# Expert rows gathered eight tiles ahead at every slot, drains at other slots, and another split of the first warm-up transposes

### What does this kernel compute?

```python
x = x + xattn(layernorm(x), ctx, ctx, mask, Wq, bq, Wk, bk, Wv, bv, Wo, bo)   # x (8,256,256), ctx (8,120,256), 16 heads of 64
h = layernorm(x).reshape(-1, 256)                                            # 2048 tokens
probs = softmax(h @ Wg); vals, idx = top_k(probs, 2)                         # 8 experts
weights = vals / (sum(vals) + 1e-9)
y_e = silu(h @ W1[e] + b1[e]) @ W2[e] + b2[e]                                # 256 -> 1024 -> 256
shared = silu(h @ Ws1 + bs1) @ Ws2 + bs2
x = x + sum_over_chosen(weight_e * y_e) + 0.1 * shared
```

### What does the change do?

After a slot GpSimd gathers the tiles that lie eight ahead of that slot's own tiles, in place of those that reuse the buffers of the slot before. Eight gathers, not fifteen, are issued before the first add, and the wait for the shared expert ahead of the ninth is gone. The 15 buffers stay. The drains come after slots 5, 11 and 17. At the start ten warm-up transposes, not sixteen, stand ahead of the turn of the context, and fourteen, not eight, behind it.

```diff
                 pool.wait_ge(s["sorted_s"], 1)
-                for q in range(XU):
-                    if q == AHEAD:
-                        pool.wait_ge(s["hp"], G * NF)
+                for q in range(AHEAD):
                     gather(q)
...
-                    if n % 7 == 6:
+                    if n % 6 == 5:
 
                         nc.gpsimd.drain()
 
-                    for q in range(XU, NBLK):
-                        if SLOT_OF[q - XU] == n - 1:
-                            gather(q)
+                    for q in range(TILE0[n] + AHEAD, min(TILE0[n + 1] + AHEAD, NBLK)):
+                        gather(q)
...
                 pe.wait_ge(s["const"], 2)
-                warm(16)
+                warm(10)
                 turn_context(0)
-                warm(8)
+                warm(14)
                 turn_rows(0)
```

### What does the profiler show before the change?

How to read it: one execution, slowest core, us unless ns; L and a number is a source line. 1 busy time by engine, 2 the same in 40 slices (tenths; PEclk the granted TensorE clock), 3 DMA queues, 4 the chain that set the end, 5 groups by cost and what they waited for, 6 DMA issues and landing times.

```text
span 622.1 us, 13320 instructions
## 1 busy us (share of the span) xinstructions
PE 603.8 (97%) x4711; PEld 536.0 (86%) x4711; DVE 362.9 (58%) x740; ACT 371.5 (60%) x1036; POOL 324.4 (52%) x347
## 2 busy tenths in 40 slices
PE   6999999999999999999999999999999999999996
PEld 5876797779776787678988999999999999999996
DVE  5576617772577437675798444656464646464632
ACT  3778608771578428856354465848484848484741
POOL 4877527874479629745170531147443655452443
PEclk9999999999999999999999999999999999999998
DMA  9401352356234453300224449896979797979341
GB/s 290 142 2 52 136 159 99 103 165 191 96 130 136 153 187 116 103 21 0 89 87 170 139 136 289 327 365 178 332 215 358 195 360 207 330 233 311 81 136 19
DMA packets 57583, 106.35 MB, mean 171 GB/s; under 512 B 8174, under 2 KB 30735, under 8 KB 55599
## 3 DMA queue, kind: packets, MB, share of 16 engines
q1 hardware_dynamic: 42094, 63.44, 31.6%
q10 hardware_dynamic: 7840, 32.30, 13.8%
q0 software_dynamic: 7584, 9.76, 7.9%
HBM read 80.24 MB, written 26.16 MB: 171 GB/s over the span
## 4 chain that ended last, share of the span: by engine, by line
PE 73%; ACT 9%; DVE 7%; POOL 6%; issue 4%; DMA 1%; POOLq 0%; ACTq 0%; DVEq 0%
ACT pr L1110 6%; PE bank_s L304 4%; PE bank_t L306 4%; PE bank_t L305 4%; PE bank_t L304 4%; PE bank_s L305 4%; PE bank_s L306 4%; PE bank_s L1604 4%; PE bank_q L304 4%; PE bank_q L306 4%; PE bank_q L305 4%; PE bank_m L304 4%; PE bank_m L305 4%; PE bank_m L306 4%; PE bank_k L305 3%
## 5 line engine op out<-in xcount | busy, mean ns | idle before, releaser
L1110 ACT ACTIVATE pr<-bank_s,nmax 128x120 f32<-128x120 f32 x256 | 88.2, 370 | 42.8 <-DVE nmax L677 42.4
L489 POOL TENSOR_TENSOR pr<-pr,rsum 128x480 f32<-128x480 f32 x64 | 62.6, 987 | 62.0 <-DVE rsum L681 61.6
L1011 DVE TENSOR_TENSOR hh_lo<-hbT,hh_hi 128x512 fp32r<-128x512 f32 x78 | 53.8, 692 | 68.6 <-ACT hh_hi L1240 60.1
L1237 ACT ACTIVATE hbT<-bank_s,b_col 128x256 f32<-128x256 f32 (+1 forms) x120 | 42.5, 420 | 67.9 <-PE bank_s L306 26.4
L576 POOL DMA_INDIRECT xs<-rows_d,sorted_i x39 | 45.6, 1170 | 64.7 <-issue 32.5
L601 POOL DMA_INDIRECT out_dram<-yw,xs x39 | 66.4, 1703 | 9.8 <-POOL nop L600 7.3
L600 POOL TENSOR_TENSOR nop<-nop 128x1 f32<-128x1 f32 x39 | 18.0, 463 | 98.8 <-issue 55.4
L1110 ACT ACTIVATION_READ_ACCUMULATOR pr<-bank_s,nmax 128x1 f32 x256 | 55.3, 216 | 0.0
L1240 ACT ACTIVATE hh_hi<-hbT 128x512 fp32r<-128x512 f32 x78 | 49.3, 632 | 2.5
L1089 ACT ACTIVATE qh<-bank_q,bias_t 128x512 f32<-128x512 f32 x32 | 22.6, 705 | 44.1 <-PE bank_q L306 41.5
L677 DVE TENSOR_REDUCE nmax<-bank_s 128x4 f32<-128x480 f32 x64 | 38.9, 650 | 6.5 <-PE bank_s L1363 5.8
(11 more groups left out here) (370 smaller groups left out, 2145.6 us busy)
## 6 DMA issues: line engine op xcount, KB each, us to landing
praw<-in_L_ffn_W SPq DMA_DIRECT2D x32, 256.0 KB, 2.8
w2s<-zg_hi SPq DMA_DIRECT2D x32, 256.0 KB, 3.5
w2s<-zg_lo SPq DMA_DIRECT2D x32, 256.0 KB, 3.7
aT_hi<-w2s SPq DMA_DIRECT2D x32, 256.0 KB
aT_lo<-w2s SPq DMA_DIRECT2D x32, 256.0 KB
w2n_hi<-w2s ACTq DMA_DIRECT2D x6, 1024.0 KB
w2n_lo<-w2s ACTq DMA_DIRECT2D x6, 1024.0 KB
wq_raw<-in_L_ffn_W ACTq DMA_DIRECT2D x5, 1024.0 KB
```

Of the source, the lines that this page charges most:

```text
L489: nc.gpsimd.tensor_tensor(pt, pt, rsum[:, n % 2, h, :].rearrange("p (t a) -> p t a", a=1).broadcast_to([P, GT, SK]), ALU.mult).then_inc(s[ ...
L1011: nc.vector.tensor_tensor(hh_lo[:, n % 2, u, :], hbT[:, i % 4, :], hh_hi[:, n % 2, u, :].bitcast(F32), ALU.subtract).then_inc(s["hh_lo_s"], 1)
L1110: last = nc.scalar.activation(pr[:, n % 2, h, t, :], bank_s[h][:, t * SK:(t + 1) * SK], ACT.Exp, bias=nmax[st], accum_out=ssum[st])
```

### How fast was the old version?

| what | value |
|---|---|
| median of 3 runs | 624.13 us |
| the profiled execution | 624.13 us, its span 622.1 us |
| TensorE busy over the span | 603.8 us (97%) |
| TensorE busy, 420 to 440 us | 19.82 of 20 us |
| TensorE busy, 540 to 580 us | 39.80 of 40 us |
| TensorE busy, 600 to 622 us | 16.20 of 22 us |
| GpSimd busy, 540 to 580 us | 15.05 of 40 us |
| granted clock, every stretch looked at up to 600 us | 1.00 |
| DMA share, 405 to 420 us | 1.05 |
| gather of one tile, GpSimd time, 39 of them | 942 / 1015 / 2007 ns (least, median, most) |
| gather, from issue to landing | 3.0 / 4.0 / 7.4 us (least, median, most) |
| add of one tile, GpSimd time, 39 of them | 1555 / 1583 / 2609 ns |

### Faster or slower?

New time over old: 1.0135, so slower.

The changed kernel takes 633.19 us, the median of six runs (630.41 to 639.87), against 624.01 us (623.41 to 625.68) for the kernel before. The ratio is 1.0135, its 95% interval 1.0105 to 1.0164: 1.35% slower, about 8.4 us. The prediction was 627.5 us, range 623.8 to 631.5. The ratio leaves out one slow run of the changed kernel (639.87), which the median contains. The profiled execution took 632.74 us, its span is 630.7 us, 8.6 us above the span before.

The account below looks back on a forecast made before the run. The prediction took TensorE to bound the expert phase. Two stalls of about 2 us gave 4 us, less 0.6 for luckier landings and nothing for the warm-up, against 624.2 us without stalls: 627.5 us, range 623.8 to 631.5.

Parts of the forecast that it names:

- TensorE bounds the expert phase, so a shorter lead can only lose there: Expert phase: TensorE is busy 39.80 of 40 us with rows gathered about thirteen tiles ahead, so nothing there can gain.
- The gathers behind the drain after slot 5 start near 468.0 and 469.3 us: GpSimd after slot 5: last add at 455.76, 12.2 us to the first gather; tiles 17 and 18 start near 468.0 and 469.3.
- A gather lands 4.0 us after its issue, by the median of the kernel before: Expert phase: gathers land 4.0 us after starting, so those behind slot 5's drain land at 473.3, TensorE wanting them at 473.40.
- Only the drains threaten the lead: Expert phase: stalls were counted only behind the drains after slots 5 and 11; slot 17's has only the last two tiles behind.
- Tile 20 is 3.1 us late at slot 11: After slot 5's drain: tile 20's gather starts at 484.3, lands at 488.3; TensorE wants it at 485.24, 3.1 us late.
- The drain after slot 11 repeats it: Expert phase: the drain after slot 11 repeats the stall behind slot 5's drain, making two stalls of about 2 us.
- the lucky case: Behind slot 5's drain: with adds landing in 7.3 us, not 9.8, tile 20 would be only 0.6 us late.
- A stall costs its own length: Expert phase: two TensorE stalls of about 2 us were counted as 4 us, less 0.6 for luckier landings.
- The warm-up counts nothing: Kernel start: fourteen transposes end near 9.3 instead of 8.16, some 0.4 us past the rows' first turn, partly hidden; counted as nothing.

### Why was the prediction right in direction and wrong in size?

The main cause: with a lead of eight tiles, some gathers land too late for TensorE's transposes. In the expert phase a gather can take 6 to 9 us from its issue to its landing, where 4.0 was counted on. The four waits for them in the profiled execution are 6.4 us, and two of them are followed by waits of 1.25 and 1.21 us; TensorE is busy for 190.43 of the 200 us from 400 to 600, where it was 198.75. With the old gather schedule put back alone the kernel took 623.46 us, and with a lead of twelve (and the last four of the twelve early gathers held back until the shared expert's first layer is done) 623.55 us, against 633.19 us as changed.

- **TensorE bounds the expert phase, so a shorter lead can only lose there: right.** TensorE's waits were 8.8 us, and the span grew by 8.6.
- **The gathers behind the drain after slot 5 start near 468.0 and 469.3 us: right, by luck.** They started at 468.01 and 469.33. The sum took 12.2 us from the slot's last add to the first gather behind the drain, from an add at 455.76. The add began at 458.76, 3.0 us later, and the gather followed after 9.25.
- **A gather lands 4.0 us after its issue, by the median of the kernel before: wrong, and this is the term that failed.** The four gathers that TensorE waited for took 8.95, 8.0, 5.9 and 6.4 us from issue to use (tiles 8, 18, 20 and 35). The old median was over only five of 39 gathers, 3.0 to 7.4 us, and the 7.4 was already there, for a gather issued at 457.63 us right behind two adds. Part of the delay is the adds: with all 39 left out and everything else kept, the two gathers timed in both kernels landed after 6.3 us and not 8.4, and after 2.8 and not 3.7. The Trainium skill, page "DMA: Bandwidth & Descriptors", section "Queues, rings and completion order", says that a DMA's semaphore increment lands only after every earlier write of that DMA engine, across its queues. By that rule a gather behind adds can't be seen as landed before them; the trace agrees, with the adds ahead of tile 8 landed by 412.42 us and its rows used at 413.40. The adds are not the whole: tile 18 took 8.0 us though all adds ahead of it had landed 1.0 us after its issue, with the DMA share at 0.94 and 1.00 in the 10 us from 470, and with no adds at all two gathers in a stretch of share 1.01 still took 6.0 and 6.3 us. That the weight loads are the rest is likely from this, but no run took them away.
- **Only the drains threaten the lead: wrong.** A drain is an instruction of GpSimd behind which its next gather left only 9.25 us after the last add began. The first wait, 2.19 us and 1.25 behind it, was at slot 4, ahead of every drain, and is 3.4 us that the sum lacked: TensorE wanted those rows 6.8 us after their gather was issued and got them after 8.95. With the drains back at their old slots the kernel took 634.54 us, with the drain behind its slot's gathers 633.69. Neither placement cures it. A drain does add to a short lead: with the drains at their old slots one held the next gather until 548.91 us and TensorE stood still for 5.95.
- **Tile 20 is 3.1 us late at slot 11: near, by luck.** The wait was 2.80 us, out of three terms that were each off. The gather left at 487.58, not 484.3, as from the add ahead to the next ones passed 12.0 us (471.72 to 483.73) and not 9.8, and the add began later too. Its rows came after 5.9 us, not 4.0. And TensorE was itself 5.4 us late by the earlier waits.
- **The drain after slot 11 repeats it: wrong.** No wait followed there in the profiled execution: the next adds came after 7.3 us (534.51 to 541.78), the pace that the prediction had named as the lucky case. The sum thus had two stalls of 2 us where four gather waits and two followers gave 8.8.
- **A stall costs its own length: not always.** With the drains at their old slots the granted clock was 0.50 for the 6 us behind the 5.95 us wait. That is half the work of those 6 us, an estimated 3 us more. In the changed kernel's own profiled execution the clock stayed at 1.00 in the stretches around the 2.19 and 2.80 us waits. Its six runs spread over 9.5 us, those of the kernel before over 2.3; that the clock does this in them as well is likely from the mean clocks of 0.988 to 0.996, but no trace of those runs shows it.
- **The warm-up counts nothing: right in the sum, by a balance that was not seen.** The weight loads of the fourteen transposes took 214 ns each, and the turn of the rows began at 9.21 us and not 8.93. Yet the first scores began 0.64 us sooner, at 14.56. Of this 0.47 us is only the context's data, which came at 5.58 us and not 6.05; over the traces with the new warm-up it came between 5.58 and 6.46. Against the later turn of the rows stands VectorE's scaling of the query bias, which took 0.16 us, where before it ran beside GpSimd's `wv_lo` and took 2.35. The warm-up alone, in the kernel before, took 623.98 us, ratio 0.9995 (0.9985 to 1.0004).

### What carries over to other kernels?

Size a prefetch lead by the slowest landing seen in the stage where the transfers will run, among its adds and loads, not by a median over a few transfers: here the median was 4.0 us over five, the slowest 7.4, and the waits came from 5.9 to 8.95. Count how late every tile may be, not only those at the visible hold-ups: here the first stall came where only two adds stood ahead. Where the matmul engine is the bound, a buffer that is already paid for is worth filling: fifteen buffers were there, and a lead of eight needs at most ten of them, the two of the slot and the eight ahead.

### What did the runs show of the hardware that was not expected?

- How long a gather of one tile takes to land depends on what else moves. Without any add it took 6.0 and 6.3 us at a DMA share of 1.01 and 2.8 us at 0.16; with the adds the same tile that took 6.3 took 8.4. Right behind adds it isn't always late: in the kernel before, one issued at 494.17 us behind two adds landed after 3.0.
- A stop of TensorE can bring its clock down for a while after it: 0.50 for 6 us behind a wait of 5.95, and 0.50 from 414.4 to 420 us behind one of 2.31. Waits of 2.19 and 2.80 in another execution left it at 1.00.
- Four more gathers in a row, at a time when nothing waited for them, went with a wait of 2.33 us of TensorE on ScalarE and 3 us of time (626.52 against 623.55 us). By what path is open.
- At the start an instruction of VectorE that used to begin just behind one of GpSimd now begins just ahead of it, and takes 0.16 us and not 2.35. The rows of the changed kernel, VectorE and GpSimd:

```profile
12.67 0.16 DVE L735 TENSOR_SCALAR bias_t<-bias_t 128x8 f32<-128x8 f32 x1
...
12.78 2.36 POOL L482 TENSOR_TENSOR wv_lo<-wv_raw,wv_hi 128x1024 fp32r<-128x1024 f32 x1 [3.40 <-ACT wv_hi L1066]
```

Before, GpSimd's instruction ran from 11.88 to 14.40 us and VectorE's from 12.07 to 14.42, 2.35 us for eight columns. The Trainium skill, page "GPSIMD Engine Reference", section "Specifications", says that GpSimd's SBUF interfaces are shared with VectorE, with contention for VectorE's instructions in a two-port mode or with two SBUF inputs; the 2.35 us against 0.16 agree with contention, while the mode of this instruction stands in no trace here.
